# First attention: the first key tile's values' products one score product earlier

**Profile.** How to read it: one execution, slowest core, us unless ns; L and a number is a source line. 1 busy time by engine, 2 the same in 40 slices (tenths; PEclk the granted TensorE clock), 3 DMA queues, 4 the chain that set the end, 5 groups by cost and what they waited for, 6 DMA issues and landing times. The chain is left out here.

```text
span 1978.1 us, 41925 instructions
## 1 busy us (share of the span) xinstructions
PE 1817.0 (92%) x11984; PEld 1338.4 (68%) x11985; DVE 1411.4 (71%) x3467; ACT 969.5 (49%) x1823; POOL 561.5 (28%) x632
## 2 busy tenths in 40 slices
PE   3999999999999999959999959999999999999996
PEld 2565565565566666558888847777777777777775
DVE  6888888888888888569655536666666666666664
ACT  1555555555555555523333335555555555555552
POOL 2222222222222222226300023333333333333311
PEclk8999999999999999979999979999999999999997
DMA  2562221112222222215422210000000000000000
GB/s 86 157 202 60 60 58 58 58 58 62 64 64 64 64 64 73 73 47 188 143 74 74 64 56 6 12 11 11 11 11 11 11 11 11 11 11 11 11 6 11
DMA packets 106335, 105.52 MB, mean 53 GB/s; under 512 B 13576, under 2 KB 76424, under 8 KB 106024
## 3 DMA queue, kind: packets, MB, share of 16 engines
q1 hardware_dynamic: 102184, 96.44, 16.4%
q0 software_dynamic: 4096, 8.40, 1.3%
HBM read 58.58 MB, written 46.14 MB: 53 GB/s over the span
## 5 line engine op out<-in xcount | busy, mean ns | idle before, releaser
L523 ACT ACTIVATE probs<-ps_b 128x512 f32<-128x512 f32 (+1 forms) x704 | 363.9, 561 | 345.5 <-PE ps_b L336 337.5
L639 DVE TENSOR_REDUCE neg_part<-ps_a 128x4 f32<-128x512 f32 x640 | 407.8, 685 | 29.3 <-PE ps_a L315 27.6
L315 PE MATMUL ps_a<-k_z,q_pk 128*128 128x512 f32 x640 | 314.2, 494 | 10.4 <-DVE neg_part L639 10.4
L778 POOL TENSOR_SCALAR_AFFINE_SELECT probs<-probs 128x512 f32<-128x512 f32 x256 | 163.7, 639 | 562.4 <-ACT probs L523 562.4
L336 PE MATMUL ps_b<-q_max,k_z 128*128 128x512 f32 (+3 forms) x1024 | 286.4, 335 | 6.5 <-ACT probs L523 5.9
L336 PEld LDWEIGHTS ps_b<-q_max,k_z 128*128 128x128 f32 x1024 | 182.2, 189 | 71.6 <-ACT probs L523 52.2
L352 PE MATMUL ps_o<-probs,v_pk 128*32 128x512 f32 (+3 forms) x2048 | 190.9, 445 | 0.0
L315 PEld LDWEIGHTS ps_a<-k_z,q_pk 128*128 128x128 f32 x640 | 123.0, 192 | 52.2 <-DVE neg_part L639 33.8
L1507 PE MATMUL ps<-xn,phi_k 128*128 128x130 f32 x1024 | 118.5, 276 | 0.0
L1701 DVE TENSOR_TENSOR h<-ps,silu 128x512 f32<-128x512 f32 x80 | 55.3, 692 | 85.4 <-ACT silu L1594 78.8
L1507 PEld LDWEIGHTS ps<-xn,phi_k 128*128 128x128 f32 x1024 | 116.0, 191 | 0.1
(11 more groups left out here) (287 smaller groups left out, 3872.8 us busy)
## 6 DMA issues: line engine op xcount, KB each, us to landing
k_z<-k_scratch SPq DMA_DIRECT2D x256, 48.0 KB
q_pk<-q_scratch SPq DMA_DIRECT2D x256, 48.0 KB
k_scratch<-kq_hi SPq DMA_DIRECT2D x32, 256.0 KB, 2.9
q_scratch<-kq_hi SPq DMA_DIRECT2D x32, 256.0 KB, 3.1
x_sorted<-zeros SPq DMA_DIRECT2D x12, 512.0 KB, 5.0
x_in<-x_sorted SPq DMA_DIRECT2D x24, 256.0 KB, 2.8
y_sorted<-y_go SPq DMA_DIRECT2D x24, 256.0 KB, 2.3
k_scratch<-kq_lo SPq DMA_DIRECT2D x16, 256.0 KB, 2.9
```

What stands on the lines that cost most here:

```text
L315: pe.matmul(bank, q_pk[:, ga, s * P:(s + 1) * P], k_z[:, ga, :, kb * P:(kb + 1) * P], start=kb > s, stop=True, skip_group_check=True).then ...
L523: act.activation(probs[:, s % 2, h0:h0 + heads, 0:n], ps_b[score_bank(B_BANKS, UNITS, g, u)][:, 0:heads * n].rearrange("p (h c) -> p h c", ...
L639: dve.tensor_reduce(neg_part[:, ga % 2, s, :, kb], ps_a[score_bank(A_BANKS, BLOCKS, ga, k)][:].rearrange("p (h c) -> p h c", h=GH), AX.X, ...
L778: pool.affine_select(out=diag, in_=diag, compare_op=ALU.is_ge, fill=0.0, base=0, pattern=[[0, GH], [-1, P]], channel_multiplier=1).then_in ...
```

**Starting point.**

- time, median of 3: 1976.91 us (1975.56 to 1982.92)
- profiled execution, its own time: 1979.82 us
- its span: 1978.1 us
- PE busy in the span: 1817.0 us (92%)
- DVE busy: 1411.4 us (71%)
- ACT busy: 969.5 us (49%)
- POOL busy: 561.5 us (28%)
- exponentials, L523: x704, 363.9 us
- score products, L336: x1024, 286.4 us
- products with the values, L352: x2048, 190.9 us
- mask on GpSimd, L778: x256, 163.7 us

**Task.**

```python
def _L0_attn_ref(x, w_qkv, b_qkv, w_out, b_out):   # x: (16, 512, 128)
    q, k, v = jnp.split(x @ w_qkv + b_qkv, 3, axis=-1)
    q, k, v = (to_heads(q), to_heads(k), to_heads(v))        # 16 heads of 8
    scores = jnp.einsum('bhid,bhjd->bhij', q, k) * attn_scale
    scores = jnp.where(j >= i, scores, -jnp.inf)
    attn = jax.nn.softmax(scores, axis=-1)
    out = jnp.einsum('bhij,bhjd->bhid', attn, v)
    out = out.transpose(0, 2, 1, 3).reshape(B, S, H)
    return out @ w_out + b_out
```

**Modification.** In step 1 the products of step 0's probabilities with the values move from behind the fourth score product of the step to between the third and the fourth. Nothing else is changed, and the number of instructions stays as it is.

```diff
-PV_AFTER = (1, 3, 1, 0)
+PV_AFTER = (1, 2, 1, 0)
```

**Predicted.** TensorE was taken to set the pace in the first attention, with short waits for ScalarE and VectorE. 16 x -0.15 + 16 x 0.04 gave about -2 us, hence 1975 us, range 1967 to 1986 us.

**Effect.** Slower: a run takes 0.51% more time than it did.

The kernel with the change took 1989.48 us (median of 7 runs, 1985.69 to 1993.37) against 1976.91 us before (also 7 runs). The ratio of the comparison is 1.0051, with a 95% interval of 1.0035 to 1.0067: slower by about 10 us. The plain difference of the medians is 12.6 us. The forecast was 1975 us with a range of 1967 to 1986 us, so the time lies above it.

What follows compares the result with a forecast made beforehand.

Steps and rivals of the forecast that it cites:

- a filled wait: Ahead of step 1's fourth score product: values' products fill TensorE's 0.20 us wait for an exponential, at most 64 x 0.20 = 13 us.
- a loss of 0.04 us: Group 1: the mask of step 1 ends 0.9 us later, about 519.36, and the values' products of step 1 wait for it.
- Groups 0 and 2 were forecast to stay: Start of step 2: the next block for the maxima waits for VectorE's first reduction whatever stands ahead, so nothing gained.
- the mask that the values' products of step 0 need is done by then: Step 1, moved values' products: their mask is already done, so they fill the 0.20 us wait.
- a gain of 0.15 us: Group 3: the exponential already queued on ScalarE, so the mask moves only about 0.5 us; 0.1 to 0.2 of 0.22 us stay.
- strongest way to the other side: Fourth score product 0.2 us later still, its load not hidden; 48 x 0.2 = 10 us; slower by over 0.5% had chance 0.18.

**Why the prediction was wrong.**

**The main cause.** The change made the kernel slower by 10 us (1989.48 us against 1976.91, ratio 1.0051), because TensorE now waits for GpSimd's mask ahead of the values' products of step 1. The mask (GpSimd's, on the probabilities of step 1) hangs on the exponential of the fourth score product of step 1. With the values' products of step 0 ahead of it, that score product starts about 1.0 us later. From its load to the values' products of step 1 the dependency chain needs 0.48 us to the exponential, 0.49 for it, 0.16 to the mask, 0.63 for it and 0.05 to the load, 1.82 us in the median between the two loads. TensorE's own way there goes over the first product of step 2. In groups 1 and 3 it takes 0.28 + 1.26 = 1.54 us, in groups 0 and 2, where VectorE holds that first product up, 0.42 + 1.26 = 1.68 and 0.39 + 1.26 = 1.65 us. The differences, 0.28 us in groups 1 and 3, about 0.15 in group 0 and 0.17 in group 2, are what the traces show as growth between the first product of step 2 and the values' products of step 1. Two changes of what stands behind the score product show it to be the cause. With GpSimd's mask of step 1 cut from 0.63 to 0.29 us (three of four heads left unmasked), the new order took 1978.96 us and the old one 1979.91. With the values' products of step 1 put behind the transposes of step 2 in three of the four groups, the new order took 1975.32 us and the old one 1975.98. With neither, the new order costs 10 us.

**The gain was put at up to 0.20 us a group, from a filled wait: half of that was there, in two groups.** The wait of 0.20 us ahead of the fourth score product did vanish. But a step that holds a 0.20 us wait isn't 0.20 us too long. With the wait, that load came 0.38 us behind the load of the score product ahead of it; without a wait, the load of the first product of step 2 still comes 0.28 us behind the load of the fourth score product. Before, three steps of 0.38, 0.37 and 1.00 us led from the third score product to the first product of step 2; after, 0.37, 1.00 and 0.28. That is 1.75 against 1.65 us: 0.10 us gained in group 1, 0.11 in group 3, nothing in groups 0 and 2. The step of 1.00 us is the load behind the values' products: its weights aren't loaded while they run (518.62 to 519.62). The Trainium skill, page "TensorEngine Tiling (Array Packing)", section "Key Properties", says that changing the tiling mode drains TensorE. The trace agrees as far as it goes: in groups 1 and 3 the full-array load behind the 128*32 products of step 0 comes 0.99 to 1.00 us behind their first load, before the change (the first product of step 2) and after it (the fourth score product). No run here tells a drain from a load that only queues behind these products.

**In group 1 a loss of 0.04 us was forecast, from a mask that comes just too late; it was 0.18.** The mechanism was the right one, the terms were too small. The load of the fourth score product moves by 1.37 - 0.38 = 0.99 us, not 0.9, and the values' products start 0.05 us behind the end of the mask, not with it. So 518.46 + 0.99 + 0.05 = 519.50 against 519.32 before.

**Groups 0 and 2 were forecast to stay, because VectorE's reduction sets the start of step 2 there: here a wait was left out.** VectorE's reduction does set it in both, as said. But the sum stopped there and didn't follow the mask to the second meeting point, the values' products of step 1, as it had for group 1. There the mask had been done for only 0.58 us in group 0 and 0.24 us in group 2. It had not started 0.16 us behind its exponential, as in groups 1 and 3, but 0.67 and 0.79 us behind it, at the moment when GpSimd ended the power that makes the reciprocal deviation. After the change nothing of that slack is left in either group: 0.15 and 0.17 us lost. In group 2, 0.11 us come back, because the transposes behind wait for VectorE's running counts in any case; 0.06 us stay.

In group 0 a second wait was left out. It was said that the mask that the values' products of step 0 need is done by then. That holds, but in this group they need GpSimd's copy of the batch's values too. In each of the eleven batches of the middle they now start 0.12 us behind the end of that copy, and 0.56 us behind the third score product instead of 0.37. The profile puts this wait down to "issue" and names no instruction; that the 0.12 us are the same in every one of these batches speaks for the copy. So the fourth score product is 1.17 us later than before in this group. Without these 0.19 us TensorE's own way would take 0.61 + 1.26 = 1.87 us, more than the 1.82 us of the chain, and group 0 would lose nothing; this is worked out from the trace, no run shows it.

**In group 3 a gain of 0.15 us was forecast; it was a loss of 0.17, the largest miss of the four.** The mask moved by 0.65 us, not 0.5 (its start lay 1.86 us behind the load of the third score product and now lies 2.51 behind it). The values' products had started 0.54 us behind the end of the mask, and 0.05 of that is the least that any such start showed; the forecast names no such slack. That the exponential had queued behind other work of ScalarE softened the move, but by a third only.

**The sum, and the step that failed.** Forecast: -0.15 us in group 3 and +0.04 in group 1 of each batch and nothing else, -2 us in all. Measured in the middle batches: +0.56 us a batch, 9 us in 16. Of the 0.67 us between the two, 0.32 lie in group 3, 0.21 in groups 0 and 2, and 0.14 in group 1. The step that failed is in all of them the mask's way to the values' products of step 1: it was sized too short in groups 1 and 3, and put at nothing in groups 0 and 2. The prediction had named a strongest way to the other side, 1987 us: the fourth score product 0.2 us later than reckoned, and groups 1, 2 and in part 0 standing for the mask. The kind of wait was the right one, but that its number is near the measured 1989.48 us is partly luck. In groups 1 to 3 the load was 0.1 us later than reckoned and not 0.2, group 2 lost 0.06 us, and group 3, which that way left out, lost 0.17.

**What to carry to other kernels.**

When a product moves behind another on the busiest engine, follow what it feeds to every point where the busiest engine waits for it again, and in every variant of the loop body; a wait that holds elsewhere (here VectorE's) ends only the first of them. Here a wait of 0.2 us was filled with 1 us of other work. The most that this gave was 0.1 us, and it made the waiting product 1 us later, so the gain is kept only if the chain behind it has at least that much slack. Where it hasn't, look for independent work to put ahead of the second meeting point: with the transposes there, both orders of this kernel were no slower than before.

**What was not expected of the hardware.**

The reason that the trace gives for an idle time can be the wrong one. In group 1, the 0.84 us ahead of the full-array weight load behind the values' products were put down to VectorE's reduction before the change and to ScalarE's exponential after it, in the same place behind the same products: the load waits for the products ahead of it, and the name says nothing of that. In both cases the instruction that the load had to wait for had ended long before: the reduction of the block three further back at 516.75 (load at 518.06), the exponential two products earlier at 518.59 (load at 519.62).

Putting the values' products of step 1 behind the transposes of step 2 in groups 0, 1 and 3, with nothing else changed, made these groups each shorter by 0.08 or 0.09 us, with the same instructions. That would be about 4 us over 16 batches, and the measured ratio (0.9978, 0.9965 to 0.9991) fits it. In the one profiled execution of that kernel the 63 periods together shrank by only 0.5 us (777.2 to 776.7), as its first batch took 1.9 us and its last 1.4 us more. Between the first product of step 2 and the score product of step 3 lay 3.22 us before and 3.13 us so. Why this order of full-array and 128*32 products is shorter was not tested.
